# Order of SyncE's stores and GpSimd's key parts at the way into the second layer of a four-layer attention kernel

**Profiler page.** How to read it: one execution, slowest core, us unless ns; L and a number is a source line. 1 busy time by engine, 2 the same in 40 slices (tenths; PEclk the granted TensorE clock), 3 DMA queues, 4 the chain that set the end, 5 groups by cost and what they waited for, 6 DMA issues and landing times. The chain is left out here.

```text
span 1085.2 us, 18788 instructions
## 1 busy us (share of the span) xinstructions
PE 1010.9 (93%) x6628; PEld 765.6 (71%) x6628; DVE 732.6 (68%) x1518; ACT 625.7 (58%) x1138; POOL 503.3 (46%) x456
## 2 busy tenths in 40 slices
PE   6888888899999889999999999999999989998998
PEld 3666665466665556787778867888788668887887
DVE  5878865567667553256479968776698787873553
ACT  2778865466665664556368744443577544456443
POOL 3789966523331041113034427765344277766331
PEclk9989999899999999999999999999999999999999
DMA  9010022633332101200023210000232200000000
GB/s 299 18 32 2 1 73 68 178 96 96 97 96 68 53 28 39 68 2 20 1 79 98 84 45 1 1 1 1 78 98 79 79 1 1 1 1 1 20 30 30
DMA packets 37155, 55.97 MB, mean 52 GB/s; under 512 B 12551, under 2 KB 29511, under 8 KB 34759
## 3 DMA queue, kind: packets, MB, share of 16 engines
q1 hardware_dynamic: 34998, 54.25, 16.3%
q10 hardware_dynamic: 2064, 0.52, 0.2%
HBM read 45.34 MB, written 9.18 MB: 50 GB/s over the span
## 5 line engine op out<-in xcount | busy, mean ns | idle before, releaser
L1814 DVE TENSOR_REDUCE nm<-ps 128x1 f32<-128x320 f32 x256 | 114.2, 485 | 55.9 <-PE ps L837 53.5
L1261 ACT ACTIVATE pT<-ps 128x512 f32<-128x512 f32 (+1 forms) x144 | 73.8, 557 | 124.9 <-PE ps L1208 90.3
L2336 POOL TENSOR_TENSOR wl<-bun_m,wh 128x512 fp32r<-128x512 f32 x64 | 80.5, 1261 | 100.4 <-ACT wh L1261 100.4
L1217 PE MATMUL ps<-v,pT 128*128 128x256 f32 x512 | 118.8, 385 | 8.5 <-DVE xr L2095 4.9
L1217 PEld LDWEIGHTS ps<-v,pT 128*128 128x128 f32 x512 | 94.7, 190 | 27.1 <-ACT pT L1261 12.5
L2395 POOL TENSOR_TENSOR pn<-p,sm 128x1024 f32<-128x1024 f32 x32 | 60.9, 1904 | 82.6 <-DVE sm L2084 82.6
L989 PE MATMUL ps<-wb,hid_high 128*128 128x512 f32 x256 | 96.9, 416 | 0.0
L1264 ACT ACTIVATE p<-p 128x1024 f32<-128x1024 f32 (+1 forms) x64 | 68.3, 1067 | 46.3 <-DVE p L2076 43.2
L1264 ACT ACTIVATE pT<-ps 128x512 f32<-128x512 f32 x160 | 85.3, 607 | 15.8 <-PE ps L851 15.6
L837 PE MATMUL ps<-ks,qs 97*128 97x320 bf16 x256 | 69.9, 307 | 9.6 <-DVE nm L1814 6.3
L1899 DVE TENSOR_TENSOR hid_low<-hidf,hid_high 128x512 fp32r<-128x512 f32 x64 | 46.9, 734 | 42.8 <-ACT hid_high L1261 42.7
(11 more groups left out here) (242 smaller groups left out, 2683.8 us busy)
## 6 DMA issues: line engine op xcount, KB each, us to landing
bun_m<-in_heads SPq DMA_DIRECT2D x32, 515.0 KB, 3.5
ks<-k_parts SPq DMA_DIRECT2D x48, 160.0 KB
qs<-q_parts SPq DMA_DIRECT2D x48, 128.0 KB
q_parts<-qp SPq DMA_DIRECT2D x8, 384.0 KB, 3.4
k_parts<-kp SPq DMA_DIRECT2D x8, 384.0 KB, 2.8
w<-in_w SPq DMA_DIRECT2D x2, 1024.0 KB, 4.9
xr<-in_x SPq DMA_DIRECT2D x1, 2048.0 KB, 16.0
out<-xr SPq DMA_DIRECT2D x16, 128.0 KB, 1.7
```

Source lines behind the costliest of these rows:

```text
L1217: last = mm(o, pT3[half][:, n, :], v3[:, bass.ds(i, 1), 4 * half + n, :], start=half == 0 and n == 0, stop=half == 1 and n == 3)
L1261: return nc.scalar.activation(o, x, ACT.Identity, bias=bias, scale=scale)
L1814: v.tensor_reduce(nm1[i % 2][:, t, h:h + 1], ps[:, u % 2, 0:KEYS1], X, ALU.max, negate=True).then_inc(D1t["maxima"].sem, 1)
L2336: g.tensor_tensor(wl3[m % 2][:, cols], bun[m % BUNS][:, cols], wh3[m % 2][:, cols].bitcast(F32), ALU.subtract).then_inc(GH["low"].sem, 1)
```

**Old kernel.**

| what | value |
|---|---|
| median of three executions | 1088.02 us |
| the profiled execution, its span | 1085.2 us |
| TensorE busy / VectorE / ScalarE / GpSimd | 93% / 68% / 58% / 46% of the span |
| mean granted TensorE clock | 0.989 |
| GpSimd, batch 1: last part of the queries ends | 175.54 us |
| GpSimd: two row operations of layer 0 (`rows0(B - 2, 1)`) | 175.50 to 177.10 us |
| GpSimd, batch 1: parts of the keys | 177.06 to 180.24 us |
| SyncE's wait for layer 0 was ended by | TensorE's output product, line 759 |
| SyncE issues the four stores of batch 0's maxima | 195.73 to 198.15 us |

**Reference program.**

```python
x = _L0_xattn_ref(x, ctx_2048, mask, ...)      # grouped attention, output product, layer norm
# layer 1: 16 heads of 16, p + k_len = 64 + 256 keys
h = jnp.concatenate([x, latents], axis=1)
q = (latents @ q_w + q_b).reshape(b, k_len, NH, DH)
kv = (h @ kv_w + kv_b).reshape(b, p + k_len, NH, DH, 2)
kmat, v = (kv[..., 0], kv[..., 1])
attn = jnp.einsum('bkhd,bnhd->bhkn', q, kmat) / DH
attn = jnp.where(full_mask[:, None, None, :], attn, -jnp.inf)
attn = jax.nn.softmax(attn.astype(jnp.float32), axis=-1)
attn_out = jnp.einsum('bhkn,bnhd->bkhd', attn, v)
...
x = _L2_xattn_ref(x, ctx_2048, ...)
x = _L3_xattn_ref(x, ctx_2048, ctx_2048, ...)
```

**Patch.** Three moves, no work added or removed. SyncE's `store1(1)` goes ahead of the wait for layer 0. The constant rows of stack 2 go behind `load1(1)`. GpSimd's key parts of batch 1 go ahead of `rows0(B - 2, 1)`.

```diff
             rows1([0])
             store1(0)
             load1(0)
+            store1(1)
             for t in (E0["projected"], E0["values"], D0t["masked"], G0s["k_low"]):
                 sp.wait_ge(t.sem, t.end(B))
             settle(sp)
-            rows1([1, 2])
-            store1(1)
+            rows1([1])
             for n in SLOTS:
                 if in_range(n + 2):
                     load1(n + 2)
+                if n == SLOTS[0]:
+                    rows1([2])
                 if in_range(n + 3) and n != SLOTS[0]:
                     store1(n + 3)
...
             wait(G1["k_low"], 0)
             parts1(1, "q")
+            parts1(1, "k")
             rows0(B - 2, 1)
             settle(pool)
-            parts1(1, "k")
             root0(B - 1, 1)
```

**Effect.** The kernel needs nearly the same time, 0.46% less.

The kernel after takes 1083.25 us (median of 9 executions, 1078.58 to 1084.19), the kernel before 1087.8 us (median of 9, measured beside it). The ratio is 0.9954, 95% interval 0.9938 to 0.9971: faster by 0.46%, 5.0 us (3.2 to 6.7).

What follows compares the result with a forecast made beforehand. TensorE was taken to bound the kernel behind the way into layer 1. Its terms, 2.2 + 3.4 + 0.3 = 5.9 us, were counted as 5.5: 1088.0 - 5.5 = 1082.5 us, range 1081.2 to 1086.2.

Steps and rivals of the forecast that it cites:

- the order of SyncE's list: Way into layer 1: six constant-row transfers delay batch 1's store and loads, so TensorE stands still 2.23 us for the stack.
- The step on GpSimd: Batch 1's key parts end about 1.6 us earlier on GpSimd, near 178.7 us, and the key store goes out then.
- The clock: Without TensorE's stop at batch 1 the clock stays full; if it falls all the same, only about 2.2 us are won.
- The local sum: Way into layer 1: stop removed 2.2, two groups of eight products 3.4, shorter products 0.3, together 5.9 us.
- a hold by the stores of the maxima: Batch 0's maxima stores land near 200.5 us and may hold layer 1's first softmax products some tenths; 5.5 us counted.
- The clock's term: Full clock behind the stop gives back about 1.7 us per group of eight products, two groups, and some 0.3 elsewhere.
- The gain did carry to the end: Behind the way into layer 1 TensorE bounds the kernel and should carry the 5.5 us to the end.
- The way to a slower kernel: Batch 6's rows, 3.2 us later on GpSimd, hold layer 0's last batch; end near 1091.2 us; slower: chance 0.05.

**Why the prediction was right, and which terms were off.**

It said 1082.5 us, by a gain of 5.5 us; measured were 1083.25 us and a ratio that stands for 5.0 us (3.2 to 6.7).

**The cause is the order of SyncE's list, and it was read rightly.** In the kernel before, six transfers of constant rows stood between the end of SyncE's wait for layer 0 (178.64 us) and batch 1's key store (183.48). So the last load of batch 1's stack went out at 194.08 us, and TensorE, which was ready at 195.04, stood still for 2.23 us and then ran at half clock. With SyncE's two moves alone, GpSimd as before, the kernel took 0.995 of the time (0.9934 to 0.9967), the whole of the gain, and TensorE did not stop. Moving nothing but the three transfers of stack 2's constant rows behind the load took the stop away too (one execution, with the stack only just in time): 5.58 us from the turning of batch 0's maxima to the first softmax product, as in the full change (5.55), against 11.80 before. This stretch is the measure in what follows.

**The step on GpSimd came true, but the gain did not need it.** The prediction had the key store go out near 178.7 us, when GpSimd ends the key parts 1.6 us earlier. It did so: 177.67 us, in an execution that was 1.10 us ahead of the one before. But in the kernel before GpSimd was ready at 180.24 and the store went out at 183.48, behind the six transfers, so GpSimd's 1.6 us were hidden behind them. With GpSimd's move alone the key store stayed at 183.66 and the stop at 2.48 us; measured twice, that kernel took 0.9985 (0.9972 to 0.9999) and 0.9999 (0.9987 to 1.0012) of the time. With SyncE's moves alone the store went out at 180.12, and the stack was early enough: GpSimd's earlier end makes it still earlier, and nobody asks for it that early.

**The clock was right: without the stop it does not fall here.** With five unused products in the place of the stop, the stack as late as before, the granted clock stayed at 1.00, which is the level of 2.4 GHz, where it had been 0.50, 1.2 GHz, and the stretch took 7.81 us. The Trainium skill, "TensorE: Matmul & The Clock Gate", section "HAM oscillation — how this bites in real kernels", describes waits for a transfer between groups of products as the way in which a kernel falls back to the lower clock; these traces agree, with 0.50 behind stops of 2.23, 2.48 and 2.61 us and 1.00 where the same time was filled. The waits of its example are longer, some 3 to 5 us. A stop does not bring the clock down each time, though: at a stop of 2.8 us near 980 us, where TensorE waits for VectorE in all eight traces, it fell in four and stayed at 1.00 in four. The prediction went by the fall in its one trace; at the stack it came in all three traces that stopped there.

**The local sum was a little too small.** The stretch is 6.25 us shorter. The first score product of batch 1 starts 2.50 us behind the maxima in the kernel before and 0.12 in the kernel after, so 2.38 us are lateness and 6.25 - 2.38 = 3.87 are the clock; the prediction had 2.2 and 3.7. The some 0.4 us that it took off again, for a hold by the stores of the maxima, did not come: the first softmax product has no idle time before it. The kernel with five unused products checks the split: its batch 1 starts 2.36 us behind the maxima, 2.24 more than after, and 5.55 + 2.24 = 7.79 against the 7.81 measured.

**The clock's term was sized from one execution.** The 3.87 us go with 10.2 us at half clock in the trace of the kernel before. Two executions with SyncE's old order (GpSimd's move alone) had 6.8 and 3.4 us at half clock and stretches of 10.28 and 10.01 us; the same subtraction leaves 10.28 - 5.55 - 2.63 = 2.1 and 10.01 - 5.55 - 2.77 = 1.7 us for the clock. Five unused products, which leave the lateness and keep the clock, won 1.7 us (0.1 to 3.3) over ten executions. So 3.7 us is rather the upper end of what the clock costs here, and by these three traces the change is worth 4.5 to 6.3 us locally; the measured 5.0 lie in that. That 5.5 came so near to 5.0 is in part luck, as the 0.4 us taken off for a hold that did not come made up for some of this; the full 5.9 us of its sum would lie in the measured interval too. Whether the shorter stretches have to do with GpSimd's order could not be settled.

**The gain did carry to the end**, as was forecast from TensorE being busy 93% of the span. The trace of after was 7.35 us ahead behind the changed place, 1.10 of them from before it. Of these 7.35 us, 7.0 were there at the last score products of the last attention; 1.5 went between 965 and 984 us, where the clock fell in this execution and not in the one of before.

**The way to a slower kernel did not come.** The prediction named the rows of batch 6, which stand behind the key parts on GpSimd after the change and might hold layer 0's last batch. They ended at 179.15 us and not at 177.10, but GpSimd then waits for VectorE in both kernels (1.59 us idle after, 1.60 before), and the lead of the trace of after was 1.11 us behind that wait, as ahead of it.

**What to carry to other kernels.**

A queue that works through a list in order makes its first items the price of all the others: look for the transfer that an engine stands waiting for, walk back in the issuing engine's timeline, and move behind it what nobody needs soon. Before speeding up what feeds a store, see which of its conditions comes last; here the producer was ready 3.2 us before the queue was. And price a stop of TensorE with the stretch behind it: 2.4 us of lateness cost up to 6.3 us, and five unused products kept the clock up while the transfer was still on its way, without delaying the product that waited for it (2.36 us behind the maxima, 2.50 before).

**What was not expected of the hardware.**

How long the clock stays low behind nearly the same stop varies widely: 10.2, 6.8 and 3.4 us behind stops of 2.23, 2.48 and 2.61 us, the last two in two executions of one kernel. And the stop of 2.8 us near 980 us, where TensorE waits for VectorE, brought the clock down in four of the eight traces and not in the other four. In the 3.4 us case the clock was still 1.00 through the window from 195 to 197 us, in which TensorE was busy for 0.00 us, and fell only inside the next. Single executions of the kernel before range from 1083.66 to 1090.28 us in one set of 23, and all the traces show the clock down for some microseconds in layer 0, and near 400 or 980 us, but not all in the same places; a difference of 2 us between two single traces says little here, and the stretch between two fixed points of one engine's timeline says more.
